# Padding writes issued one at a time, and the normalised rows scaled on ScalarE, in a fused decoder layer

**Profile.** One profiled execution on the slowest core, in us unless ns is written; L12 is line 12 of the kernel. 1 busy time (PEld: TensorE's weight loads), 2 busy tenths in 40 slices (PEclk: granted clock), 3 DMA queues, 4 the chain that ended last, 5 costly groups with the idle time before them and its releaser, 6 DMA issues.

```text
span 480.0 us, 8968 instructions
## 1 busy us (share of the span) xinstructions
PE 391.3 (82%) x2322; PEld 319.0 (66%) x2323; DVE 277.4 (58%) x895; ACT 224.3 (47%) x481; POOL 219.6 (46%) x222
## 2 busy tenths in 40 slices
PE   4589997199999885880796899999999999999800
PEld 3456565176767653660685799888899999999700
DVE  0433146036454754152368988767788888888635
ACT  1234577066676463551363355454455555555500
POOL 1031454042423138674121677677733368873332
PEclk9679999599999997986597999999999999999965
DMA  8710329912194001111010222222221432113252
GB/s 245 214 59 1 92 59 210 174 32 77 58 181 83 2 30 45 45 39 50 13 27 23 60 76 82 66 72 83 71 58 50 136 104 88 49 55 94 71 186 88
DMA packets 44025, 38.99 MB, mean 81 GB/s; under 512 B 5248, under 2 KB 37888, under 8 KB 44000
## 3 DMA queue, kind: packets, MB, share of 16 engines
q1 hardware_dynamic: 39456, 29.34, 26.1%
q0 software_dynamic: 4544, 9.35, 5.4%
HBM read 22.08 MB, written 16.59 MB: 81 GB/s over the span
## 4 chain that ended last, share of the span: by engine, by line
PE 51%; POOL 20%; DVE 9%; DMA 8%; issue 8%; ACT 2%; SPq 0%; DVEq 0%; POOLq 0%; ACTq 0%
PE s L386 19%; POOL hrows L1186 12%; PE o_acc L403 8%; POOL yrows L1226 5%; PE gb L593 5%; DMA xT_s<-xT 3%; PE gb L595 2%; DVE xa L1087 2%; PE tb L590 2%; PE ab L590 2%; PE vb L590 1%; DMA hrows<-hk,pos 1%; PE gb L412 1%; POOL scales L1125 1%; PE vb L468 1%
## 5 line engine op out<-in xcount | busy, mean ns | idle before, releaser
L1226 POOL DMA_INDIRECT yrows<-ysb,target x78 | 75.5, 967 | 88.3 <-DVE ysb L1046 79.4
L593 PE MATMUL gb<-w,turned_hi 112*128 x312 | 98.9, 364 | 1.4 <-DVE ysb L1046 1.4
L1186 POOL DMA_INDIRECT hrows<-hk,pos x64 | 61.9, 967 | 31.2 <-issue 30.3
L644 ACT ACTIVATE shared<-s 128x512 f32<-128x512 f32 x64 | 37.7, 597 | 77.8 <-PE s L386 77.8
L386 PE MATMUL s<-w_hi,hT_hi 128*128 x156 | 69.2, 444 | 1.1 <-DVE hT_lo L1034 1.0
L403 PE MATMUL o_acc<-shared,vN_s 128*128 128x512 f32 x128 | 69.2, 632 | 1.0 <-ACT shared L644 1.0
L595 PE MATMUL gb<-w,turned_lo 112*128 x312 | 69.6, 223 | 0.0
L593 PEld LDWEIGHTS gb<-w,turned_hi 112*128 112x128 f32 x312 | 62.2, 199 | 6.6 <-issue 1.9
L595 PEld LDWEIGHTS gb<-w,turned_lo 112*128 112x128 f32 x312 | 60.0, 192 | 0.0
L386 PE MATMUL s<-w_hi,hT_lo 128*128 x156 | 58.3, 374 | 0.0
L386 PE MATMUL s<-w_lo,hT_hi 128*128 x156 | 57.9, 371 | 0.0
(11 more groups left out here) (177 smaller groups left out, 822.1 us busy)
## 6 DMA issues: line engine op xcount, KB each, us to landing
hrows<-silu SPq DMA_DIRECT2D x6, 838.5 KB, 14.3
hrow<-hrows SPq DMA_DIRECT2D x78, 64.5 KB
hk<-yrows SPq DMA_DIRECT2D x8, 512.0 KB, 4.0
w_raw<-w13T SPq DMA_DIRECT2D x8, 448.0 KB, 3.7
xT_s<-xT SPq DMA_DIRECT2D x8, 256.0 KB, 7.6
out<-xa SPq DMA_DIRECT2D x8, 256.0 KB, 2.3
w_raw<-w2T SPq DMA_DIRECT2D x8, 224.0 KB, 4.3
yrows<-ysb,target POOLq DMA_INDIRECT x78
```

Of the source, the lines that this page charges most:

```text
L593: nc.tensor.matmul(gbank[:, 0:2 * P], aT_hi[:, u, c, :], w2_2[:, bass.ds(at_c, 2 * P)], start=(c == 0), stop=False)
L644: nc.scalar.activation(gated[:, c % 2, :], sbank[c % 2][:], ACT.Gelu).then_inc(s["gelu_done"], 1)
L1186: G.indirect_dma_start(hrows[h], bass.IndirectOffsetOnAxis(pos[k][:, t:t + 1], 0), hk_rows[:, t, :], None).then_inc(scattered[h][k], 16)
L1226: G.indirect_dma_start(yrows[m // FT], bass.IndirectOffsetOnAxis(target[:, m:m + 1], 0), ysb[:, m % FU, :], None).then_inc(y_free[m % FU], 16)
```

**Timings so far.**

- time, median of 3 runs (lowest to highest): 481.11 us (479.27 to 482.01)
- the profiled execution: time, span: 481.85 us, 480.0 us
- busy TensorE, VectorE, ScalarE, GpSimd: 391.3, 277.4, 224.3, 219.6 us
- 115 to 135 us and 135 to 155 us (one iteration each): TensorE busy: 19.96, 20.00 us
- the same: ScalarE busy: 13.94, 13.96 us
- 80 to 115 us (one iteration): TensorE busy, granted clock: 22.05 us, 0.80
- padding writes: count, size of each, median from issue to landing: 6, 838.5 KB, 14.3 us
- loads of `xT`: count, size of each, median from issue to landing: 8, 256.0 KB, 7.6 us
- data moved by DMA, 132 to 144 us: 181 GB/s

**Task.**

```python
# x (32,128,128), ctx (32,77,128), bank k and v (1024,128), 8 experts of width 448
s = layernorm(x) @ k.T                                  # 4096 x 1024
x = x + gelu(s / norm(s) * sqrt(1024)) @ v
q, kk, vv = layernorm(x) @ Wq.T + bq, ctx @ Wk.T + bk, ctx @ Wv.T + bv
x = x + softmax(q @ kk.T) @ vv
h = rms_weight * rmsnorm(layernorm(x))
top2 of softmax(h @ gate_w.T), weights renormalised
x = x + sum over the two experts e of weight_e * (silu(h @ w1_e.T) * (h @ w3_e.T)) @ w2_e.T
```

**Patch.** The three padding writes of a buffer, which stood together behind the loads of groups 2 and 5, now go out singly behind the loads of groups 1 to 6: buffer 0 behind groups 1, 2 and 3, buffer 1 behind groups 4, 5 and 6. The rows `hn` are scaled by the inverse norm `rn` on ScalarE, at step 3 of an iteration, and no longer on VectorE.

```diff
-            def fill(h):
+            def fill(h, u):
                 sp.wait_ge(s["consts"], CONSTS)
                 rows = hrows[h].rearrange("(m u p) r -> u p m r", u=FU, p=P)
-                for u in range(FU):
-                    sp.dma_start(rows[u], spread(pad[:, u, :], 1, FT // FU)).then_inc(s["zfill"], 16)
+                sp.dma_start(rows[u], spread(pad[:, u, :], 1, FT // FU)).then_inc(s["zfill"], 16)
 
             for g in range(1, NG):
                 if g + 1 < NG:
@@
                 load_c(g)
-                if g == FILL_0:
-                    fill(0)
-                if g == FILL_1:
-                    fill(1)
+                if g <= HALVES * FU:
+                    fill(*divmod(g - 1, FU))
@@ scalar
+            def normed(g):
+                act.wait_ge(s["rn_ready"], g + 1)
+                for j in range(GT):
+                    t = nc.scalar.activation(hn[:, j, :], xa[:, g * GT + j, :], ACT.Copy, scale=rn[:, j:j + 1])
+                t.then_inc(s["hn_ready"], 1)
@@
-                     [],
+                     [(normed, 1)],
                      [(residual, -3), (copy_hnT, 1)],
@@ if i == FIRST:
+                    normed(0)
                     copy_hnT(0)
@@ vector
-            def normed(g):
-                dve.wait_ge(s["rn_ready"], g + 1)
-                for j in range(GT):
-                    t = V.tensor_scalar(hn[:, j, :], xa[:, g * GT + j, :], rn[:, j:j + 1], None, ALU.mult)
-                t.then_inc(s["hn_ready"], 1)
@@
-            order = [(add_bank, -1), (norms, 1), (norm2, -1), (normed, 1), (add_attn, -2), (copy_hnT, 1), (norm3, -2),
+            order = [(add_bank, -1), (norms, 1), (norm2, -1), (add_attn, -2), (copy_hnT, 1), (norm3, -2),
                      (shift, -1), (rows3, -2), (copy_logits, -2), (sums, -1)]
@@ if i == FIRST:
                     norms(0)
-                    normed(0)
                     copy_hnT(0)
```

More of the change, by code:

```diff
@@ L27 @@
 CB = 2
-FILL_0 = 2
-FILL_1 = 5
 HALVES = 2
```

**Forecast.** TensorE was taken to set the pace in the first part, 20 us per undisturbed iteration. Writes summed to -10.5 us and scalings to +1.3 us, gains carrying to the end: 472.0 us, range 467.5 to 477.5.

**Effect.** Run time went down by 2.9%.

The change takes 466.53 us (median of 4 runs, 464.94 to 469.15) where the kernel before takes 480.69 us. The ratio is 0.9711, with a 95% interval of 0.9658 to 0.9764. The direction was forecast, the size was not quite: the lower end of the range was 467.5 us.

A forecast was written before the change was run, and what follows sets the result against it.

The forecast's parts named there:

- The long wait: Iteration 3: the xT load of group 4, held 14.08 us behind three writes of buffer 0, stops costing that: -14 us.
- One write ahead of a load: After the change one write, a third of 14.3 us, about 4.7 us, stands ahead of each xT load.
- The wait left for group 4: Its xT load lands near 85 us, TensorE is ready at 82 to 83: 2 to 3 us of waiting, counted +2.5.
- The new wait for group 3: Its xT load, now behind a write, lands near 63.5 us instead of 59; TensorE wants it by 61: +2 us.
- The low clock after the long wait: TensorE leaves the wait for group 4 at a lower granted clock, 0.80 over the stretch; removing this gives -1 us.
- the price of the scalings on ScalarE: Four scalings take 0.87 us on VectorE, 1.64 us on ScalarE; moving them costs +1.3 us in sum.
- Late at step 4 in iterations 1 to 5: ScalarE splits weights just before, so scaled rows come about 0.4 us late for the transposes: +2 us.
- Iteration 0: VectorE's slow 2.85 us of scalings at 29.75 us leave the path: a gain of about 1.5 us.
- The first group: With its scalings on ScalarE, the first group pays 0.8 us more.
- The strongest way to end slower: ScalarE delays its GELUs 1.5 us every iteration, the early write delays expert loads and splits: 484 us; slower by over 0.5%: 0.05.

**Why the prediction was too cautious.**

**The main cause of the gain is the queue.** Before, three padding writes of 838.5 KB each stood ahead of the `xT` load of group 4, and TensorE was idle for 12.9 us. With one write ahead of each such load it waits 2.2 us for group 3 and 0.7 us for group 4. With the writes moved alone, the kernel took 472.38 us against 483.75 us, 11.4 us less. The prediction put this part at 10.5 us, and its mechanism was right. Of the 11.4 us, 9.7 can be placed: from the start of iteration 1 to that of iteration 4 the kernel with the writes moved alone took 66.46 us, and a kernel of the same set that kept the three writes together took 76.20 us. Where the rest lies no trace shows. The terms of the forecast:

- *The long wait, -14 us.* This was the load's time from issue to landing, 14.08 us. TensorE stood idle for 12.9 us of it.
- *One write ahead of a load, 4.7 us.* Without a write ahead, `xT` loads of groups 3 and 4 landed 4.4 to 4.8 us after issue; behind one write they took 8.10 and 9.05 us, about 4 us more.
- *The wait left for group 4, +2.5 us.* With the writes moved alone the load landed at 84.84 us, as forecast, and TensorE waited 2.3 us; in the full change it waited 0.7 us.
- *The new wait for group 3, +2 us.* It was 2.2 us.
- *The low clock after the long wait, -1 us.* This one did not come as forecast. The iteration behind the long wait took 21.30 us at a granted clock of 0.92 before and 19.76 us at 1.00 after, 1.5 us less. But the clock now fell one iteration earlier, behind the new wait of 2.2 us: TensorE's busy time there was 20.24 us at 1.00 before and is 21.56 us at 0.92 after, 1.3 us more. In sum 0.2 us was won.

The Trainium skill, page "DMA: Bandwidth & Descriptors", section "Queues, rings and completion order", says that each DMA engine consumes the descriptors of a ring in order. The trace agrees: an `xT` load of 256 KB landed 14.08 us after its issue behind three writes, and 8.10 and 9.05 us after it behind one.

**The step that failed is the price of the scalings on ScalarE.** It was forecast as a loss of 1.3 us and measured as a gain: with the scalings moved alone the kernel took 481.47 us against 483.75, 2.3 us less. These 3.6 us are about two thirds of the 5.5 us between 472.0 forecast and 466.53 measured. The writes gave 0.9 us more than forecast, and the kernel before was 0.4 us faster in the median of the comparison; some 0.6 us are left over, less than two sets differ by. Three terms of the scalings were mis-sized. (TensorE wants the scaled rows of the next group at step 4 of an iteration.)

- *Late at step 4 in iterations 1 to 5, +2 us.* TensorE waited for the rows once, 0.60 us in iteration 1, and not in iterations 2 to 5. Even the 0.60 us were no loss: that iteration took 17.89 us with the scalings moved alone and 18.27 us before, where it had waited 1.0 us for a GELU of ScalarE. The later iterations of 20.10 us stayed at 20.10 us. The forecast took 1.64 us for four scalings on ScalarE from another instruction, one with a scale and a bias for each row. The new one has only the scale and takes 1.27 us. These rows of the timeline after show how little room there was (ScalarE, then TensorE):

```profile
127.88 0.62 ACT L697 CAST w<-w_raw 112x512 fp32r<-112x512 f32 x1
128.40 0.60 ACT L639 ACTIVATE shared<-s 128x512 f32<-128x512 f32 x1
128.89 1.27 ACT L644 ACTIVATE hn<-xa,rn 128x128 f32<-128x128 f32 x4
```

```profile
130.45 0.60 PE L375 MATMUL tb<-ident,hn 128*128 128x128 f32 x4
```

The rows are ready at 130.16 us and wanted at 130.45. At 1.64 us they would have been 0.1 us late; the 0.4 us of the forecast also held an estimate of when the GELU ahead of them would end.

- *Iteration 0, -1.5 us.* The slow scalings on VectorE were on the path, as forecast. The stall they caused was 2.0 us and went away whole.
- *The first group, +0.8 us.* Four scalings there take 1.28 us on ScalarE and 0.88 on VectorE, which costs 0.4 us.

**Why VectorE was slow there.** Its four scalings took 2.92 us while GpSimd split the first expert's weights, and 0.87 us in the six iterations after it. With the same four scalings left on VectorE but run 3 us earlier, ahead of that split, they took 0.87 us and the kernel 481.37 us, as fast as with ScalarE. So the slowness comes from the overlap, and the gain from scaled rows that are ready in time; the choice of the engine is only one way to it. The Trainium skill, page "SBUF — State Buffer", section "Who interferes with whom", says that VectorE's `tensor_scalar` can run in a mode that needs the ports shared with GpSimd, that whichever of the two engines issues second is blocked for the whole instruction of the other, and that ScalarE never waits. For the long passes of the split the trace agrees: GpSimd's pass, which starts first, keeps its 2.1 us, VectorE's scalings stretch from 0.87 to 2.92 us (one of them to 1.30 us), ScalarE's take 1.27 us beside the same pass. For a small GpSimd instruction it does not: in five later iterations an instruction of 1.01 us on 128x4 values starts about 0.2 us after the first of the four scalings, the others run beside it, and the four still take 0.87 us.

```profile
119.95 0.87 DVE L814 TENSOR_SCALAR hn<-xa,rn 128x128 f32<-128x128 f32 x4
```

```profile
120.12 1.01 POOL L1125 TENSOR_TENSOR rstd<-t,neghalf 128x4 f32<-128x4 f32 x1 [0.49 <-DVE t L832]
```

So not every overlap with GpSimd slows VectorE. Which mode VectorE ran in is not seen in the trace, and why the small instruction does no harm was not tried.

**The strongest way to end slower did not come.** It had ScalarE delay its GELUs in every iteration and the early write delay the expert loads. ScalarE's busy time in an iteration rose from 13.9 to 15.2 us of 20.1, and TensorE's busy time still fills the iteration. ScalarE waited 1.0 us in all for expert weights between 42 and 160 us, against 1.9 us before.

**What the padding writes still cost.** With no write ahead of the loads of groups 3 and 4 the kernel took 464.47 us, against 467.67 us for the full change in the same set. From the start of iteration 1 to that of iteration 4 it took 59.56 us against 62.53, so 3.0 of the 3.2 us lie there. The two remaining waits, 2.9 us in sum, are gone, and so is the low clock behind the first (TensorE's busy time in iteration 2 is 20.21 us at 1.00 against 21.53 us at 0.92); waits of TensorE for other engines, of 0.7 and 0.5 us, took back a part.

**What to carry to other kernels.**

When a large transfer nobody waits for shares a queue with loads, ask of each load behind it how soon it is wanted; move the transfer to where the next load has most slack (here 18 us between issue and use, against 8), which beat splitting it by a further 3.2 us. When an elementwise step is several times slower in one iteration than in the others, look at what GpSimd does at that moment before blaming its size or its place. A wait that was cut from 12.9 to 2.2 us still had 1.3 us of low clock behind it, about what the long one had. Price an operation on another engine by the row of the same form of it: a scale with a bias took 1.64 us for four, a scale alone 1.27 us.

**What the runs showed of the hardware.**

- A short wait of TensorE cost as much clock as a long one. The iteration behind a wait of 12.9, 15.4 or 15.5 us had a granted clock of 0.91 to 0.92 and took 21.3 to 21.6 us, and TensorE's busy time behind waits of 2.1 to 3.2 us was 21.4 to 21.6 us at 0.92 to 0.93, in five places. Behind waits of 0.7 and 0.8 us, and without a wait, it was 19.8 to 20.2 us at 1.00. The lower level stood at the start of such an iteration: behind the long wait of the kernel before it was 0.50, which is 1.2 GHz, for 2 us, and 1.00, which is 2.4 GHz, from 98 us on.
- The overlap with GpSimd's split occurs a second time in the kernel before. The four scalings into `hk` take 3.93 us there and 1.11 us in the next three iterations.

```profile
77.69 3.93 DVE L881 TENSOR_SCALAR hk<-xa,mv,scales 128x128 f32<-128x128 f32 x4
...
112.10 1.11 DVE L881 TENSOR_SCALAR hk<-xa,mv,scales 128x128 f32<-128x128 f32 x4
```

```profile
77.97 2.08 POOL L1147 TENSOR_TENSOR w_lo<-w_raw,w_hi 128x896 fp32r<-128x896 f32 x1 [0.54 <-ACT w L696]
```

The change leaves this one as it was, 3.96 us. Whether it costs time was not tried.

- The same transfers took different times from set to set. The `xT` load of group 4 behind one padding write landed 8.10 and 8.67 us after its issue in the two profiles of the change, 10.18 and 10.93 us after it in two kernels of the set in which the kernel before took 483.75 us. Behind three writes it was 14.08 us in the kernel before, and 16.09 and 16.21 us in two kernels of that set.
- The granted clock of iteration 0 varied between executions: the full change took 17.00 us for it at 0.86 in one and 15.92 us at 0.92 in the other. The kernel before took 20.84 us at 0.80. With the writes moved alone, and so with the same slow scalings, it took 18.02 us at 0.94. In the kernel before the clock was 0.61 from 33 to 37 us, right behind the stall of 1.99 us; with the writes moved alone it stayed at 1.00 behind the same stall. The 3.8 us between the two first profiles in iteration 0 are therefore part stall and part clock; the 2.3 us measured with the scalings moved alone are the price to use. What sets the clock so early in the kernel was not tried.
